# Attention block in float32 on one core: two buffers in turn for the transposed blocks of probabilities, in place of one

**Profile.** One profiled execution on the slowest core, in us unless ns is written; L12 is line 12 of the kernel. 1 busy time (PEld: TensorE's weight loads), 2 busy tenths in 40 slices (PEclk: granted clock), 3 DMA queues, 4 the chain that ended last, 5 costly groups with the idle time before them and its releaser, 6 DMA issues.

```text
span 2025.1 us, 26835 instructions
## 1 busy us (share of the span) xinstructions
PE 2007.7 (99%) x8750; PEld 1641.5 (81%) x8750; DVE 1601.0 (79%) x2834; ACT 784.7 (39%) x1201; POOL 20.9 (1%) x41
## 2 busy tenths in 40 slices
PE   9999999999999999999999999999999999999999
PEld 5878887888888888888888888888888888888887
DVE  7687788877878788787887878778787887878872
ACT  3234425244343433524334253443434434244340
POOL 0000000000000000000000000000000000000000
PEclk9999999999999999999999999999999999999999
DMA  4463544536344363444635445264453635446243
GB/s 166 156 192 110 169 162 135 178 109 211 116 155 156 134 212 108 154 143 150 202 119 158 145 143 192 109 186 145 136 174 116 212 107 162 149 140 207 88 140 110
DMA packets 182601, 306.57 MB, mean 151 GB/s; under 512 B 16689, under 2 KB 147761, under 8 KB 174385
## 3 DMA queue, kind: packets, MB, share of 16 engines
q1 hardware_dynamic: 181184, 303.12, 45.3%
q10 hardware_dynamic: 1392, 3.15, 0.4%
HBM read 201.34 MB, written 104.86 MB: 151 GB/s over the span
## 4 chain that ended last, share of the span: by engine, by line
PE 80%; DMA 8%; DVE 7%; SPq 3%; issue 2%; ACT 0%; DVEq 0%; ACTq 0%
PE ps L425 26%; PE ps L427 26%; PE ps L426 26%; DMA scratch<-blocks_out 7%; DVE blocks_out L1133 4%; SPq L314 3%; DMA w_pt<-wp_t 1%; PE ps L680 1%; DVE prob L1126 1%; DVE ps L1108 1%; DVE max_part L1098 0%; DMA blocks_in<-scratch 0%; DVE neg_shift L1117 0%; ACT prob L754 0%; DVE row_inv L1124 0%
## 5 line engine op out<-in xcount | busy, mean ns | idle before, releaser
L425 PE MATMUL ps<-up_hi,tv_hi 128*128 128x512 f32 x1024 | 398.6, 389 | 1.3 <-DVE tv_lo L1144 1.3
L426 PE MATMUL ps<-up_lo,tv_hi 128*128 128x512 f32 x1024 | 398.4, 389 | 0.0
L427 PE MATMUL ps<-up_hi,tv_lo 128*128 128x512 f32 x1024 | 398.3, 389 | 0.0
L1133 DVE STREAM_TRANSPOSE blocks_out<-prob 128x1024 f32<-128x1024 f32 x128 | 159.4, 1245 | 114.5 <-DMA scratch<-blocks_out 110.9
L764 ACT ACTIVATE up_hi<-blocks_in 128x1024 fp32r<-128x1024 f32 x128 | 135.7, 1060 | 242.0 <-DMA blocks_in<-scratch 242.0
L425 PEld LDWEIGHTS ps<-up_hi,tv_hi 128*128 128x128 f32 x1024 | 192.2, 188 | 42.1 <-DVE tv_lo L1144 2.1
L427 PEld LDWEIGHTS ps<-up_hi,tv_lo 128*128 128x128 f32 x1024 | 192.2, 188 | 39.8
L426 PEld LDWEIGHTS ps<-up_lo,tv_hi 128*128 128x128 f32 x1024 | 192.2, 188 | 39.8
L425 PE MATMUL ps<-ms_hi,x_hi 128*128 128x512 f32 x512 | 201.0, 393 | 8.9 <-ACT prob L754 8.9
L754 ACT ACTIVATE prob<-ps,neg_shift 128x1024 f32<-128x1024 f32 x128 | 142.8, 1116 | 170.6 <-DVE neg_shift L1117 170.6
L427 PE MATMUL ps<-ms_hi,x_lo 128*128 128x512 f32 x512 | 199.3, 389 | 0.0
(11 more groups left out here) (161 smaller groups left out, 3327.4 us busy)
## 6 DMA issues: line engine op xcount, KB each, us to landing
scratch<-blocks_out SPq DMA_DIRECT2D x512, 128.0 KB, 2.8
blocks_in<-scratch SPq DMA_DIRECT2D x128, 512.0 KB, 3.3
x_in<-x SPq DMA_DIRECT2D x62, 512.0 KB, 5.2
res<-x SPq DMA_DIRECT2D x64, 256.0 KB, 3.8
blocks_in<-x SPq DMA_DIRECT2D x64, 256.0 KB, 3.9
out<-res SPq DMA_DIRECT2D x64, 256.0 KB, 2.8
out<-blocks_in SPq DMA_DIRECT2D x64, 256.0 KB, 2.5
ms_hi<-sum_parts SPq DMA_DIRECT2D x15, 1024.0 KB, 5.7
```

What stands on the lines that cost most here:

```text
L425: nc.tensor.matmul(acc, left_hi, right_hi, start=start, stop=False, skip_group_check=adds)
L426: nc.tensor.matmul(acc, left_hi, right_lo, start=False, stop=False, skip_group_check=adds)
L427: return nc.tensor.matmul(acc, left_lo, right_hi, start=False, stop=stop, skip_group_check=adds)
L1133: nc.vector.transpose(blocks_out[:].rearrange("p (q t a) -> p t q a", q=NQ, t=NT), prob[:, n % 2, :].rearrange("p (t q a) -> p t q a", q=N ...
```

**Timings so far.**

| what | value |
|---|---|
| median time, of 3 runs | 2023.6 us (2022.39 to 2024.62) |
| profiled execution: its time, its span | 2026.93 us, 2025.1 us |
| busy in the span: TensorE matmul (PE) | 2007.7 us, 99% |
| VectorE (DVE), ScalarE (ACT) | 1601.0 us, 79%; 784.7 us, 39% |
| granted TensorE clock | 0.999 |
| VectorE idle ahead of `transpose_blocks`, for the DMAs that copy `blocks_out` out | 110.9 us in 95 waits, longest 6.4 |
| DMA `scratch<-blocks_out`, median from issue to landing | 2.8 us, 512 of them |
| DMA `blocks_in<-scratch`, median from issue to landing | 3.3 us, 128 of them |

**Task.**

```python
xn = group_norm(x, gamma, beta)                     # 32 groups
q, k, v = conv1x1(xn, wq, bq), conv1x1(xn, wk, bk), conv1x1(xn, wv, bv)   # each [512, 1024]
energy = jnp.einsum('bci,bcj->bij', q, k) * scale   # [1024, 1024]
attn = jax.nn.softmax(energy, axis=-1)
out = jnp.einsum('bij,bcj->bci', attn, v)
return conv1x1(out, wp, bp) + x
```

**Patch.**

`blocks_out` has two halves, and tile n uses half n % 2. The transpose of tile n waits until the copy out of tile n - 2 has landed, where it waited for that of tile n - 1. The other uses of `blocks_out` take half 0. All instructions and their order on each engine stay.

```diff
-        blocks_out = sb("blocks_out", [P, N])
+        blocks_out = sb("blocks_out", [P, 2, N])
...
-                return blocks_out[:, n * HN:(n + 1) * HN] if kk else (s1_buf, s125_buf)[n][:]
+                return blocks_out[:, 0, n * HN:(n + 1) * HN] if kk else (s1_buf, s125_buf)[n][:]
...
                 sp.wait_ge(s_blocks, NT * b + n + 1)
-                blocks = blocks_out[:].rearrange("p (r t a) -> p r t a", r=NQ, t=NT)
+                blocks = blocks_out[:, n % 2, :].rearrange("p (r t a) -> p r t a", r=NQ, t=NT)
...
             def transpose_blocks(b, n):
-                if not (at_start(b) and n == 0):
-                    dve.wait_ge(s_spill, 16 * NQ * (NT * b + n))
+                if not (at_start(b) and n < 2):
+                    dve.wait_ge(s_spill, 16 * NQ * (NT * b + n - 1))
                 dve.wait_ge(s_scaled, NT * b + n + 1)
-                nc.vector.transpose(blocks_out[:].rearrange("p (q t a) -> p t q a", q=NQ, t=NT),
+                nc.vector.transpose(blocks_out[:, n % 2, :].rearrange("p (q t a) -> p t q a", q=NQ, t=NT),
                                     prob[:, n % 2, :].rearrange("p (t q a) -> p t q a", q=NQ, a=Q)
                                     ).then_inc(s_blocks, 1)
...
-                        add_kdot(b + 1, k, blocks_out[:])
+                        add_kdot(b + 1, k, blocks_out[:, 0, :])
...
-                    image_sums(b + 1, blocks_out[:])
+                    image_sums(b + 1, blocks_out[:, 0, :])
```

**Outcome.** Change in run time: -0.3%.

The changed kernel takes 2017.35 us as a median of 8 runs (2016.87 to 2018.04), beside 2023.13 us (2022.39 to 2024.62) for the kernel before in the same comparison: ratio 0.997, 95% interval 0.9961 to 0.9979. That is 5.8 us faster, where 12.9 were forecast; 2017.35 lies above the range of 2008.7 to 2014.5.

A forecast was written before the change was run, and what follows sets the result against it. TensorE was taken to bound the kernel, so only its waits could be won: 15 x 0.86 = 12.9 us off, 2023.6 - 12.9 = 2010.7 us, with a range from 2008.7 to 2014.5.

The forecast's parts named there:

- TensorE bounds the kernel and only its own waits count: TensorE is busy 2007.7 us of a 2025.1 us span; VectorE's 110.9 us of waiting is mostly off that path.
- the repeated wait cost 0.86 us an image and would vanish: First product of V waits for ScalarE's fifth exponential in 15 images; 0.86 us each would go, 12.9 us in all.
- The wait vanishes, nothing else stops TensorE: ScalarE, free from 838.10, can start the exponential (begun at 840.91) over 0.86 us earlier; TensorE then meets no other wait.
- no work is added: Whole kernel: the change adds no work that would reduce the 12.9 us gain.
- its way to a slower kernel: Next copy out shares the fetch's transfer engines; fetch lands 3 us later, ScalarE's exponential is delayed: about 2028 us, slower 0.03.
- the first image gives nothing: The first image has no wait of the first product of V for the fifth exponential, so it gains nothing.

**Why the prediction was too low.**

Main cause: the change removed the wait that it was forecast to remove, but a second wait had stood right behind it, covered by it, and most of the freed time went there. Before, the first product of V (`v_turn(0)`) waited in each of 15 images for ScalarE's fifth exponential, and the forecast was that all of this, 12.9 us, would go. After the change TensorE no longer waits there. It waits, 12 matmuls later, at the product `p3` of the last pair, for ScalarE's copy of a partial score (L747), which stands in ScalarE's order behind the split of a block fetched from DRAM (L764). With that copy moved ahead of the split, and nothing else, the changed kernel took 2008.3 us in place of 2017.35. By the starts of the matmuls, gaps after the first image cost 13.5 us before, 8.3 after, and no two starts over 0.4 us apart were left with the copy moved. The same move in the kernel with one buffer gave nothing (2023.68 us beside 2023.88), since there the first wait still covered the second.

- That TensorE bounds the kernel and only its own waits count: right. VectorE's wait for the copy out fell by 108.5 us (110.9 to 2.4), and the kernel gained 5.8.
- That the repeated wait cost 0.86 us an image and would vanish: right. In the image read, the exponential ends 1.95 us ahead of its use, and the product after it starts with no gap. With the transpose of tile 3 alone waiting for the copy out of tile n - 2, and all others as before, that wait was gone from all 15 later images too.
- "The wait vanishes, nothing else stops TensorE": this is the step that failed. In its place the wait for the copy at `p3` cost 8.3 us in all. The trace before showed what was missed. In the image read, the copy ended at 844.72 and its product began at 845.04, 0.32 us of slack, while TensorE was to come 0.88 us earlier. For the slack to hold, the copy had to move up too; but it came after a split of block 2, and that block's fetch was issued only at 838.60. At the median of 3.3 us it landed at about 841.9, and the split began at 842.02, so it could move by 0.1 us unless the fetch itself was issued earlier. With only the wait of tile 3's transpose relaxed the kernel took 2025.6 us beside 2023.9: the new wait took back everything.
- That no work is added: right of the instructions, but the same transfers take longer. A fetch takes a median of 3.8 us in place of 3.3, since the next copy out follows 0.46 us behind it and not 1.28. The forecast had this mechanism only as its way to a slower kernel, with ScalarE's split delayed by it; it acted at about a sixth of the 3 us assumed there. With three quarters of one copy out an image held until the fetch had landed, the changed kernel took 2013.5 us in place of 2017.35. The waits in front of the transposes had also kept the transfers apart.
- That the first image gives nothing: wrong by a small term. The kernel before waits there twice for VectorE's part of a split of V, which stands behind the transposes in VectorE's order. By the starts this cost 1.8 us, and 1.5 in the one-buffer kernel with the copy moved; in the three kernels with every transpose relaxed it is gone.
- The range had no case for a partial gain: its upper end, 2014.5, still asks for 9.1 us, and the forecast named nothing that would give less, save the slower kernel. Estimated with the 0.32 us of slack and the 0.1 by which the split could move, the gain is 15 x 0.42 = 6.3 us, 2023.1 - 6.3 = 2016.8. That this is near 2017.35 is partly luck: the fetch was also issued earlier (a mean of 3.35 us ahead of `v_turn(0)`, beside 2.80 with tile 3's transpose alone relaxed), and took longer.

The Trainium skill says in "PSUM — Partial Sum Buffer", section "Engine vs sequencer instructions", that the queues of ScalarE and VectorE are strict FIFO. By that rule the copy can't pass the split, and the trace agrees: in the changed kernel the copy began 2.35 us after the start of the product that follows its input (837.77, beside 835.42), and with the copy moved ahead of the split 0.2 us after it (831.81, beside 834.33 - 12 x 0.227 = 831.61). In "DMA: Bandwidth & Descriptors", section "Two DMAs through the same engine are not ordered", the Trainium skill says that descriptors within one queue of one engine start in order but are pipelined. The runs fit that, since a fetch issued first was still lengthened by what came behind it, from 3.3 to 3.8 us; they don't show in which part of the path the two meet.

The gaps don't add up to the medians exactly, since one execution of each kernel was profiled. With the first image they come to 15.3 us before (13.5 and 1.8) and 8.3 after, 7.0 apart, and the medians are 5.8 apart; the one-buffer kernel with the copy moved, as fast as the kernel before, has 13.8, which is 5.5 above the changed one. Of the 9.0 us that the moved copy gave, 8.3 are in the gaps counted, and 0.25 in one image where `p3` started 0.36 us after its forerunner, below the 0.4 that was counted; the rest stays open. With tile 3's transpose alone relaxed the gaps cost 18.8 us, 3.5 above the kernel before, while the medians are 1.7 apart; but the execution profiled there was the slowest of ten, 2028.08 beside a median of 2025.57.

**What to carry to other kernels.**

When a wait on the busiest engine is to go, move that engine's next instructions up by the time saved and check each wait behind it for its slack: who makes the operand, when it was done, and what stands ahead of the maker in its own order. An instruction that waits for a DMA shouldn't stand ahead of one that the bounding engine needs soon. A second buffer also lets transfers run into one another, so compare their times from issue to landing before and after.

**What the runs showed of the hardware.**

Two transfers of 512 KB that overlap more take longer: with the next copy out 0.46 us behind a fetch in place of 1.28, a fetch took a median of 3.8 us in place of 3.3, and each 128 KB quarter of the copy out 3.5 in place of 2.8. That the first is slowed by what follows it is shown by holding three quarters of one copy out: the fetch ahead of it took 3.56 us from issue to use, in place of 3.83, as a mean of 15. For the copy out the two medians are all there is.

A gap on TensorE costs more than the gap. After each that was counted, the first matmul holds the next start back for 0.33 to 0.35 us in place of 0.227, so 0.11 us is lost besides, at a mean granted clock of 0.999 to 1.000 in these profiles. A short gap can go unseen among the waits of the matmuls: they are shown 0.39 us long and start 0.227 us apart, so that a product of the changed kernel that started 0.49 us after its forerunner (838.41 us) has no idle time beside it, and still 0.38 us were lost. The weight load ahead of it does show the wait, 0.53 us for ScalarE's copy.
